# The transposed, twice normalised x of an mLSTM and RWKV block as a scaled copy of the once normalised one

### What is the reference?

```python
xn = _layernorm(x, axis=-1)                 # eps 1e-5: (x - m) * rstd
out = x + attn(xn, ...) + ffn(xn, ...)

# attn: normalises again (eps 1e-6), then every projection reads that
xn2 = layernorm(xn, ln_g, ln_b)             # = (x - m) * rstd * e, up to ln_g, ln_b
x_t = xn2 @ W_up_l.T + b_up_l
r_t = xn2 @ W_up_r.T + b_up_r
x_c = silu(causal_conv_feat(x_t))           # then q, k, skip, gates from x_c; v, o from x_t
...                                         # mLSTM scan, head norm, (hn + x_skip) * silu(r_t), W_down

# ffn: mixes each token of xn with the token before it
xr = mu_r * xn + (1 - mu_r) * x_prev
xk = mu_k * xn + (1 - mu_k) * x_prev
ffn = sigmoid(xr @ W_r.T) * (square(relu(xk @ W_k.T)) @ W_v.T)
```

### Which lines change?

The transposition of `xa` and its ring bank go, and so does the normalisation that wrote it. GpSimd now ends its scale chain with `e` alone. The sync engine stores the 256 values of `e` to DRAM and loads them back, spread over all 128 partitions (`e_all`). VectorE multiplies the transposed `xf` in PSUM by `e_all` into `xa_wide` (x_scale), a buffer that shares its memory with the low part. ScalarE copies the high part from there, after front_mix_prev instead of ahead of it, and x_low subtracts it in place. x_scale waits for ScalarE's front_mix_prev, which reads the same bank.

```diff
-        return [(p, 0, 0) for p in ["xf", "xa"] + FRONT]
+        return [(p, 0, 0) for p in ["xf"] + FRONT]
...
-        out += [(p, h + 1, 0) for p in ("xf", "xa")] if front else []
+        out += [("xf", h + 1, 0)] if front else []
...
+        def spread_scale(sp, n):
+            sp.wait_ge(scale_ready, n + 1)
+            sp.dma_start(e_dram.rearrange("(c p) -> p c", p=T), ln_sc[:, 3, :],
+                         allow_slow_non_contiguous=True).then_inc(e_saved, 16)
+            sp.wait_ge(e_saved, 16 * (n + 1))
+            if n > 0:
+                sp.wait_ge(xa_scaled, n)
+            sp.dma_start(e_all[:], e_dram.partition_broadcast(T)).then_inc(e_spread, 16)
...
-            link(nc.gpsimd.tensor_tensor(e, t, minus_half[:, 0:2], ALU.pow))
-            nc.gpsimd.tensor_tensor(both, rstd, e, ALU.mult).then_inc(scale_ready, 1)
+            nc.gpsimd.tensor_tensor(e, t, minus_half[:, 0:2], ALU.pow).then_inc(scale_ready, 1)
...
+        xa_wide, xa_t = zip(*[whole_and_halves(f"xa_t{h}", [T, KD, HALF]) for h in range(2)])
...
             def transposes_x(kind, b, r, n):
-                for use, src in (("xf", xf), ("xa", xa)):
-                    bank, filled = take(kind, b, (use, r, 0))
-                    ...
+                bank, filled = take(kind, b, ("xf", r, 0))
+                ...
-            def conv(kind, b, r, h):
-                emptied(kind, b, ("xa", r, 0))
+            def conv(kind, b, r, n, h):
+                pe.wait_ge(xa_lo_ready, n + 1)
...
-            def front_x(kind, b, r, n, h):
-                bank, _ = filled(kind, b, ("xa", r, 0))
-                nc.scalar.activation(xa_t[h][0][:].rearrange("p k t -> p (k t)"), bank,
-                                     ACT.Copy).then_inc(xa_hi_ready, 1)
+            def front_x(n, h):
+                act.wait_ge(xa_scaled, n + 1)
+                nc.scalar.activation(flat(xa_t[h][0][:]), flat(xa_wide[h][:]), ACT.Copy).then_inc(xa_hi_ready, 1)
...
-                        front_x(kind, b, h + 1, n + 1, (h + 1) % 2)
                         front_mix_prev(kind, b, h + 1, n + 1)
+                        front_x(n + 1, (h + 1) % 2)
...
-                    for dst, k in ((xf, 0), (xa, 2)):
-                        ins = nc.vector.tensor_scalar(dst[:, c, :], xin[:, c, :], ln_mv[:, c, 0:1],
-                                                      ln_sc[:, k, c:c + 1], ALU.subtract, ALU.mult)
+                    ins = nc.vector.tensor_scalar(xf[:, c, :], xin[:, c, :], ln_mv[:, c, 0:1], ln_sc[:, 0, c:c + 1],
+                                                  ALU.subtract, ALU.mult)
...
+            def x_scale(kind, b, r, n, h):
+                bank, _ = filled(kind, b, ("xf", r, 0))
+                dve.wait_ge(e_spread, 16 * (n + 1))
+                dve.wait_ge(mix_prev_ready, n + 1)
+                nc.vector.tensor_tensor(xa_wide[h][:], bank.rearrange("p (k t) -> p k t", k=KD),
+                                        e_all[:].unsqueeze(1).to_broadcast([T, KD, HALF]),
+                                        ALU.mult).then_inc(xa_scaled, 1)
...
                             k_weighted(kind, b, h, 1)
+                            if front:
+                                x_scale(kind, b, h + 1, n + 1, h2)
                             v_copy(kind, b, h, 1)
                             if front:
-                                x_low(kind, b, h + 1, n + 1, h2)
+                                x_low(n + 1, h2)
```

More of the change, by code:

```diff
@@ L149, in mlstm_rwkv_block @@
         ln_sc = sb("ln_sc", [T, 4, 2])
+        xa_scaled = sem("xa_scaled")
         small_loaded = sem("small_loaded")
@@ L169, in mlstm_rwkv_block @@
         scale_ready = sem("scale_ready")
+        e_saved = sem("e_saved")
+        e_spread = sem("e_spread")
+        e_all = sb("e_all", [T, 2 * T])
+        e_dram = nc.dram_tensor("scale_scratch", [2 * T], F32, kind="Internal").ap()
+        def spread_scale(sp, n):
[6 more added lines that the diff above has]
+            sp.dma_start(e_all[:], e_dram.partition_broadcast(T)).then_inc(e_spread, 16)
         dve_settled = sem("dve_settled")
         pool_settled = sem("pool_settled")
-        SCALE_STEPS = 6
+        SCALE_STEPS = 5
         def settle(eng, count):
@@ L187, in x_stats, with front_scale @@
             nc.vector.bn_aggr(ln_mv[:, 1, :], ln_st[:, 1, :]).then_inc(stats_ready, 1)
-        def front_scale(pool, n):
+        def front_scale(pool, n, kept=None):
             k = [0]
@@ L200, in front_scale @@
             settle(pool, pool_settled)
+            if kept is not None:
+                pool.wait_ge(e_saved, kept)
+                settle(pool, pool_settled)
             var = ln_mv[:, :, 1]
-            rstd, t, both, e = (ln_sc[:, i, :] for i in range(4))
+            rstd, t, _, e = (ln_sc[:, i, :] for i in range(4))
             link(nc.gpsimd.tensor_scalar(t, var, EPS_OUTER, None, ALU.add))
@@ L347, in _ @@
                                      ).then_inc(stage_loaded[name], 16)
+                spread_scale(sp, 0)
             @block.gpsimd
@@ L541, in mlstm_rwkv_block @@
         xa = sb("xa", [T, 2, D])
-        xa_t = [halves(f"xa_t{h}", [T, KD, HALF]) for h in range(2)]
         xf_last = sb("xf_last", [T, KD])
@@ L592, in mlstm_rwkv_block @@
         row_f = sb("row_f", [H, HALF])
-        row_F = sb("row_F", [H, HALF])
+        row_pair = sb("row_pair", [40, HALF])
+        row_F, row_M = (row_pair[at:at + H, :] for at in (0, 32))
         row_g = row_i
         row_m = [sb(f"row_m{h}", [H, 1 + HALF]) for h in range(2)]
-        row_M = sb("row_M", [H, HALF])
         rows_aw = sb("rows_aw", [40, HALF])
@@ L603, in mlstm_rwkv_block @@
         xa_hi_ready = sem("xa_hi_ready")
+        xa_lo_ready = sem("xa_lo_ready")
         mix_first_ready = sem("mix_first_ready")
@@ L706, in body @@
                 for h in range(2):
+                    if not (last and h == 1):
+                        spread_scale(sp, b * 2 + (h + 1))
                     if not last:
@@ L740, in transposes_x @@
                 pe.wait_ge(xh_ready, n + 1)
-                for use, src in (("xf", xf), ("xa", xa)):
-                    bank, filled = take(kind, b, (use, r, 0))
[L743 to L747, removed]
+                bank, filled = take(kind, b, ("xf", r, 0))
+                for k in range(KD):
+                    for c in range(2):
+                        mm = pe.transpose(bank[:, k * HALF + c * T:k * HALF + (c + 1) * T],
+                                          xf[:, c, k * T:(k + 1) * T], ident[:])
+                mm.then_inc(filled, 1)
             def three(dst, w, act, first, last):
@@ L915, in half_end @@
                 if front:
-                    conv(*ahead, (h + 1) % 2)
+                    conv(*ahead, n + 1, (h + 1) % 2)
                     ffn_k(*ahead, n + 1)
@@ L938, in first_front @@
                 transposes_x(*first, 0)
-                conv(*first, 0)
+                conv(*first, 0, 0)
                 ffn_k(*first, 0)
@@ L1145, in body @@
                         front_heads(kind, b, h + 1, "k", 1)
-            front_x("first", 0, 0, 0, 0)
             front_mix_prev("first", 0, 0, 0)
+            front_x(0, 0)
             front_mix_high("first", 0, 0, 0)
@@ L1250, in body @@
                     if front:
-                        front_scale(pool, n + 1)
+                        front_scale(pool, n + 1, 16 * (n + 1))
                     mask(b, h, 1)
@@ L1294, in x_normalise, with x_low @@
                 for c in range(2):
-                    for dst, k in ((xf, 0), (xa, 2)):
-                        ins = nc.vector.tensor_scalar(dst[:, c, :], xin[:, c, :], ln_mv[:, c, 0:1],
-                                                      ln_sc[:, k, c:c + 1], ALU.subtract, ALU.mult)
+                    ins = nc.vector.tensor_scalar(xf[:, c, :], xin[:, c, :], ln_mv[:, c, 0:1], ln_sc[:, 0, c:c + 1],
+                                                  ALU.subtract, ALU.mult)
                 ins.then_inc(xh_ready, 1)
-            def x_low(kind, b, r, n, h):
-                bank, emptied = filled(kind, b, ("xa", r, 0))
+            def x_scale(kind, b, r, n, h):
[5 more added lines that the diff above has]
+                                        ALU.mult).then_inc(xa_scaled, 1)
+            def x_low(n, h):
                 dve.wait_ge(xa_hi_ready, n + 1)
-                hi, lo = (a[:].rearrange("p k t -> p (k t)") for a in xa_t[h])
-                nc.vector.tensor_tensor(lo, bank, hi.bitcast(F32), ALU.subtract).then_inc(emptied, 1)
+                hi, lo = (flat(a[:]) for a in xa_t[h])
+                nc.vector.tensor_tensor(lo, flat(xa_wide[h][:]), hi.bitcast(F32), ALU.subtract
+                                        ).then_inc(xa_lo_ready, 1)
             def mix_first(n, h):
@@ L1600, in _ @@
             nc.vector.memset(v_sb[:].rearrange("p (h w) -> p h w", h=H)[:, :, HD:HW], 1.0).then_inc(buffers_ready, 1)
-            x_low("first", 0, 0, 0, 0)
+            x_scale("first", 0, 0, 0, 0)
```

(1 more changed line is left out.)

### What did one profiled run look like?

How to read it: one execution, slowest core, us unless ns; L and a number is a source line. 1 busy time by engine, 2 the same in 40 slices (tenths; PEclk the granted TensorE clock), 3 DMA queues, 4 the chain that set the end, 5 groups by cost and what they waited for, 6 DMA issues and landing times.

```text
span 1680.3 us, 37020 instructions
## 1 busy us (share of the span) xinstructions
PE 1636.9 (97%) x12792; PEld 1458.7 (87%) x12792; DVE 1264.2 (75%) x2833; ACT 754.0 (45%) x1793; POOL 1030.5 (61%) x1506
## 2 busy tenths in 40 slices
PE   7899999999999999999999999999999999999996
PEld 5788888988889888888988889898888998888995
DVE  4587777787777787777787777788777778777774
ACT  3444345444445444444544444534444544434541
POOL 6175656675656666556666565666565667565665
PEclk9999999999999999999999999999999999999998
DMA  7101111101111101111101111101111110111110
GB/s 235 33 23 48 44 51 50 35 25 47 44 50 50 38 22 50 47 44 50 50 14 45 47 44 50 51 26 34 47 44 50 50 35 25 47 44 51 51 31 22
DMA packets 112396, 77.61 MB, mean 46 GB/s; under 512 B 7904, under 2 KB 108640, under 8 KB 112368
## 3 DMA queue, kind: packets, MB, share of 16 engines
q1 hardware_dynamic: 109904, 77.26, 16.0%
q10 hardware_dynamic: 2464, 0.01, 0.1%
HBM read 68.33 MB, written 8.91 MB: 46 GB/s over the span
## 4 chain that ended last, share of the span: by engine, by line
PE 81%; DVE 9%; issue 4%; DMA 1%; ACT 1%; POOL 1%; SPq 0%; POOLq 0%; ACTq 0%; DVEq 0%
PE ring L751 13%; PE ring L753 11%; PE ring L752 11%; PE ring L829 9%; PE ring L831 8%; PE ring L830 8%; PE num_ps L874 5%; PE sc_ps L845 4%; PE num_ps L867 3%; PE ring L854 2%; DVE mixed_lo L1338 2%; PE ring L745 2%; PE sc_ps L884 2%; DVE mixed L1327 2%; PE ring L895 1%
## 5 line engine op out<-in xcount | busy, mean ns | idle before, releaser
L1120 ACT ACTIVATE k_w<-sr 128x512 f32<-128x512 f32 x64 | 40.2, 629 | 325.7 <-DVE sr L1429 325.7
L1195 POOL TENSOR_TENSOR sr<-sr,mhg_all 128x512 f32<-128x512 f32 x64 | 82.1, 1283 | 147.7 <-DVE sk L1444 147.7
L1189 POOL TENSOR_SCALAR_AFFINE_SELECT dec<-dec 128x1024 f32<-128x1024 f32 x64 | 70.5, 1102 | 153.2 <-ACT dec L1112 153.1
L1112 ACT ACTIVATE dec<-dec,cols_aw 128x128 f32<-128x128 f32 x512 | 153.2, 395 | 0.0
L751 PE MATMUL ring<-xc_hi,wk_hi 128*128 128x256 f32 x512 | 148.0, 289 | 0.0
L753 PE MATMUL ring<-xc_hi,wq_lo 128*128 128x256 f32 x512 | 144.9, 283 | 0.0
L752 PE MATMUL ring<-xc_lo,wk_hi 128*128 128x256 f32 x512 | 144.8, 283 | 0.0
L751 PE MATMUL ring<-xc_hi,wq_hi 128*128 128x256 f32 x512 | 144.8, 283 | 0.0
L752 PE MATMUL ring<-xc_lo,wq_hi 128*128 128x256 f32 x512 | 144.8, 283 | 0.0
L753 PE MATMUL ring<-xc_hi,wk_lo 128*128 128x256 f32 x512 | 144.7, 283 | 0.0
L1181 POOL TENSOR_TENSOR base<-base,xa 128x512 f32<-128x512 f32 x32 | 41.5, 1297 | 152.1 <-DVE xa L1409 152.1
(11 more groups left out here) (246 smaller groups left out, 5654.1 us busy)
## 6 DMA issues: line engine op xcount, KB each, us to landing
dec<-row_scratch SPq DMA_DIRECT2D x128, 256.0 KB, 4.1
g_all<-row_scratch SPq DMA_DIRECT2D x64, 256.0 KB, 3.9
xin<-in_L_attn_x_dram SPq DMA_DIRECT2D x32, 256.0 KB, 2.7
out_dram<-base SPq DMA_DIRECT2D x64, 128.0 KB, 1.9
stage<-in_L_attn_W_q_dram SPq DMA_DIRECT2D x1, 1024.0 KB, 7.3
stage<-in_L_attn_W_k_dram SPq DMA_DIRECT2D x1, 1024.0 KB, 9.9
stage<-in_L_attn_W_v_dram SPq DMA_DIRECT2D x1, 1024.0 KB, 6.7
stage<-in_L_attn_W_o_dram SPq DMA_DIRECT2D x1, 1024.0 KB, 8.9
```

The source lines that it names most:

```text
L1112: ins = nc.scalar.activation(dec[c][:, j, i, :], dec[c][:, j, i, :], ACT.Exp, scale=-1.0, bias=cols_aw[:, c, hd:hd + 1])
L1189: nc.gpsimd.affine_select(out=d, in_=d, compare_op=ALU.is_ge, fill=0.0, base=0, pattern=[[0, H], [1, T]], channel_multiplier=-1).then_inc( ...
L1195: nc.gpsimd.tensor_tensor(sr[c][:], sr[c][:], mhg_all[:], ALU.mult).then_inc(gain_ready, 1)
```

### What were the times without the change?

| | |
|---|---|
| median of the runs | 1682.38 us |
| profiled execution | 1682.08 us, span 1680.3 us |
| PE busy | 1636.9 us, 97% of the span |
| DVE busy | 1264.2 us, 75% |
| POOL busy | 1030.5 us, 61% |
| ACT busy | 754.0 us, 45% |
| PE share of the chain that ended last | 81% |
| DVE share of that chain | 9% |
| mean granted TensorE clock | 0.993 of full speed |
| DMA, mean over the span | 46 GB/s |

### What was expected?

TensorE, busy for 97% of the span, was taken to pay in full for delays where the change acts. 1682.4 + 13 (fronts) + 2 (first front) = 1697 us, a little taken off: 1694 us, range 1676 to 1710 us.

### Faster or slower?

The edit cost 2.5% of the run time.

The kernel became slower by 2.5%: 1724.03 us, the median of 6 runs (1720.03 to 1729.02), against 1681.85 us before in the same runs; the ratio is 1.0252, with a 95% interval of 1.0230 to 1.0275. The profiled execution took 1720.03 us, its span is 1718.3 us.

A forecast was written before the change was run, and what follows sets the result against it.

The forecast's parts named there:

- its sign: Whole kernel: slower by over 0.2% with a chance of 0.72, within 0.2% 0.10, faster by over 0.2% 0.18.
- TensorE saves 14 us, four transposes in each front: TensorE, xf and xa transposes 0.44 us apart: at best 32 x 0.44 = 14 us go, giving 1668 us; expected lost on VectorE.
- v_copy starts late and the numerators with it, by 0.3 us: VectorE's multiply ahead of v_copy waits for front_mix_prev: second numerators 0.3 us later; 16 x 0.3 us in fronts not awaiting mixed_lo.
- The low part ends 0.5 us later; where TensorE waits for mixed_lo, this 0.5 us reaches it: Ahead of FFN k: low part ends near 808.3 instead of 807.76; 16 x 0.5 us in fronts where TensorE waits.
- The forecast sum of 13 us for the fronts: All fronts, 16 of each kind: 16 x 0.5 + 16 x 0.3 = 13 us lost.
- The first front loses about 2 us: Ahead of the first convolution: mix_prev and the multiply, 1.56 + 0.68 us, stand in series with nothing to hide behind.
- the trip is hidden in the later fronts: Every later front: the trip of e through DRAM should be over by the time it is wanted; no loss counted.
- The rival: VectorE runs ahead as two normalisations go, 1671 us: VectorE has slack before FFN k, TensorE keeps most of 14 us: about 1671 us; faster by over 0.2%, chance 0.18.

### Why was the prediction right in its sign and too small?

The prediction was 1694 us, with 1676 to 1710 us as its range, and the kernel took 1724.0 us. The changed kernel multiplies the transposed xf by e on VectorE and makes the low part from that product in SBUF, where the kernel before transposed a second array and took the low part from PSUM.

**The main cause.** Of the 42 us lost, 10 come with the trip of e (stored to DRAM and spread back over the partitions) and the packing of two rows of the gates into one buffer: the kernel before with these alone took 1691.8 us against 1681.4. The other 32 come for the most part from VectorE, which begins the FFN's mixing 1.0 us later in a front without a state update and 1.6 us later in one with it (4.96 and 6.15 us after the front's first xf transpose, instead of 3.96 and 4.52). Two things make it late, and as they overlap, either is enough for most of the delay.

- The SBUF operand. The low part has both its operands in SBUF now and meets GpSimd's product of hid and sr; a short product behind it, in the fronts with a state update, meets GpSimd's next one. In a kernel that still transposed twice, into two PSUM banks, so that the multiply had no wait for ScalarE and there was neither that hole in TensorE's work nor a fall of the clock, the low part from SBUF took 1.73 us and the kernel 1720.7 us; with the low part taken from PSUM (and e left out of it) it took 0.69 us and the kernel 1691.8. This is the largest single effect that was shown, 29 us.
- The shared bank. The multiply waits for ScalarE's front_mix_prev, which reads the same bank, so the low part starts at 3.7 us instead of 3.07. With the low part taken from PSUM in the changed kernel, and this wait left, the mixing was still 0.7 and 1.2 us late and the kernel took 1719.6 us.

With both gone, in the kernel of 1691.8 us, the mixing is on time.

A smaller part is the clock. v_copy stands behind the multiply. That leaves TensorE idle for 0.69 us ahead of the second numerators, and after 16 of 31 such holes the clock fell to half for 3.4 us. With the hole filled by work, and all else left, one fall was left and the kernel took 1715.0 us; with v_copy ahead of the multiply there was none and it took 1715.9. The falls cost about 5 us in the profiled execution, an estimate from its steps: a step from front to front took 50.30 and 51.31 us (without and with a state update) where the clock stayed up, and 50.76 and 51.49 us where it fell. The hole itself cost nothing, as the step was 50.34 and 51.34 us with the hole filled.

With the multiply ahead of front_mix_prev, which closes the hole and puts the low part just ahead of GpSimd's product, the changed kernel took 1704.6 us.

**TensorE saves 14 us, four transposes in each front.** The size is right: the v product starts 0.36 instead of 0.79 us after the first xf transpose. None of it reached the end, as TensorE waits for other engines further on.

**v_copy starts late and the numerators with it, by 0.3 us.** The times are right: v_copy was forecast for 2.94 us after the first xf transpose and started at 2.91, and the numerators start at 3.72 instead of 3.39 us. That this 0.3 us reaches the end of the fronts without a state update is not: with v_copy put ahead of the multiply the numerators started at 2.96 us, and the step to the next front was 50.32 us, as in the changed kernel's fronts without a fall, 50.30. What sets the step there is TensorE's wait ahead of the down product, which the kernel before has too, 0.8 us. And the prediction did not ask what the idle time does to the clock. No wait of the kernel before in its loop had brought it down, though some were longer, up to 0.9 us.

**The low part ends 0.5 us later; where TensorE waits for mixed_lo, this 0.5 us reaches it.** This step failed. The start was right (3.64 us forecast, 3.69 measured), but the term was sized with the 0.68 us of the low part from PSUM, and the short product behind it had no term. From SBUF the low part took 1.06 us and ended 1.0 us later than before, and the short product took 1.22 instead of 0.77 us. The mixing started 1.0 us later in one kind of front and 1.6 us in the other, and FFN k by 1.7 us in the latter, 1.1 where the clock stayed up. The forecast sum of 13 us for the fronts stands against 28 in the trace, of which about 5 are the falls of the clock and 5 the packed rows. The Trainium skill, in "GPSIMD Engine Reference", section "Specifications", lists the SBUF interfaces as shared with VectorE, with contention for instructions that have two SBUF inputs; the traces agree, with 1.73 us against 0.69 for the same operation. The trace of the kernel before had shown it already: the product of 4 elements on each partition took 0.77 us there and ended with GpSimd's.

**The first front loses about 2 us.** This step failed too. Its convolution started 8.9 us later and the second front 8.4 us later (110.9 instead of 102.5 us), 7.8 of which the trip alone gave in the kernel before. The prediction counted mix_prev and the multiply in series and passed over the trip of e there, although nothing hides it: the store of 256 values of 4 bytes took 8.4 us, and the block that prepares the weights can't end before. That the trip is hidden in the later fronts was right: VectorE waited for it once more, 0.7 us.

**Rows packed into one buffer.** The prediction didn't mention them. Alone they cost 5 us (1686.2 against 1680.8), since two operations of VectorE in a chain that TensorE waits for start 0.08 us later each behind the one before them. The Trainium skill, in "VectorE: DVE Perf Modes", section "Two Vector instructions with no wait between them", says that an instruction is held until all earlier ones have finished when one of its inputs, or its output, starts in another group of 32 partitions than the first input, or the output, of the one before. One of the two operations writes row_M and the other reads it; it now starts on partition 32 and the rest on 0, and the 0.43 us against 0.35 agree with this.

**The rival: VectorE runs ahead as two normalisations go, 1671 us.** It hardly ran ahead: k_weighted started 0.93 us after the first xf transpose instead of 1.08, and then VectorE sat idle for 0.69 us ahead of the multiply, as it had sat for 0.71 us ahead of v_copy before.

What stays open is whether the 14 us can be had at all; a kernel with the transposes gone, the low part from PSUM and nothing of VectorE's waiting for front_mix_prev wasn't tried. Why only 16 of the 31 holes were followed by a fall is open too.

### What carries over to other kernels?

Before a copy moves from PSUM to SBUF, look at what GpSimd does in that moment: an operation of VectorE with two operands in SBUF may take the time of GpSimd's besides its own. When an operation is put ahead of one that feeds TensorE, give it nothing to wait for: a hole that a later wait would have hidden may still bring the clock down. Where two delays run side by side, one repair shows little: filling the hole gave 9 us and taking the low part from PSUM gave 4, while putting the multiply first, which eased both, gave 19. Then sort the stretches of one trace by whether the event is in them; here the steps with and without a fall of the clock told its price at once.

### What did the runs show of the hardware?

- An operation of VectorE with both operands in SBUF and one of GpSimd did not run side by side. The one that came second took longer, by somewhat less than was left of the first: the low part took 1.73 us when it started 0.07 us behind GpSimd's product, and GpSimd's product 1.79 instead of 1.27 us when it started 0.03 us behind the low part. Even a product of 4 elements on each partition took 1.2 us. With one operand in PSUM the low part took 0.69 us beside the same product of GpSimd.
- A hole of 0.69 us in TensorE's work, between the short matmuls of the numerators, was followed by 3.4 us at 1.2 GHz in 16 of 31 fronts. Waits elsewhere were followed by no fall in the loop: up to 0.9 us ahead of the down product in the kernel before, and up to 1.7 us ahead of FFN k with v_copy put first.
- With two rows on different groups of 32 partitions in the same columns, two of four VectorE operations in a chain started 0.08 us later behind the one before them; the third, which has a semaphore to wait for, started 0.45 us behind the second instead of 0.44.
- A store of 256 single values of 4 bytes took 8.4 us until the next DMA could start, more than the 4.9 us of the load that spread them over 128 partitions.
